# The start of an audio tower kernel: order of loads, split of the patch weights, place of the other weights

## The edit

Samples of block 0 are loaded first, then the two halves of the patch weights, then the three embedding constants, which get a semaphore of their own. The patch weights are split half by half of the outputs, and the first embedding waits tap by tap. The splits of W_in, the products with W_out, and the constants of A_log move from ahead of body 0 into body 0 on ScalarE and VectorE, at given places between the block work. W_out is loaded into the buffer of the experts' second weights (`w2raw`) rather than one of its own, and the experts' first load waits until it was read. Cut to its core:

```diff
@@ loads
+            load_x(0, 0)
             for c in range(2):
                 sp.dma_start(wtraw[:, c, :], tok_W[c * DH:(c + 1) * DH, :]).then_inc(c_wt[c], 16)
-            load_x(0, 0)
+            for dst, src in ((tokb, tok_b), (gamma, tok_gamma), (beta, tok_beta)):
+                sp.dma_start(dst[:, :], src.partition_broadcast(T)).then_inc(c_tok, 16)
             load_x(1, 1)
             sp.dma_start(wiraw[:, :, :], W_in.rearrange("(c p) k -> p c k", p=DH)).then_inc(c_wi, 16)
-            for dst, src in ((tokb, tok_b), (gamma, tok_gamma), (beta, tok_beta), (dtb, dt_bias),
-                             (alog, A_log)):
+            for dst, src in ((dtb, dt_bias), (alog, A_log)):
                 sp.dma_start(dst[:, :], src.partition_broadcast(T)).then_inc(c_const, 16)
-            sp.dma_start(woraw[:, :, :], W_out.rearrange("(c p) d -> p c d", p=128)).then_inc(c_const, 16)
+            sp.dma_start(w2raw[:, :, :], W_out.rearrange("(c p) d -> p c d", p=128)).then_inc(c_const, 16)
...
                 if piece(g - 1):
+                    if isinstance(g, int) and g == 1:
+                        sp.wait_ge(v_wo, NC)
                     need(sp, p_w1, 2 * (g - 1))
                     load_experts(g - 1)
@@ ScalarE
+            high(0, 0)
+            for c in range(2):
+                for r in range(PL // 2):
+                    act.wait_ge(t_wt, c * (PL // 2) + r + 1)
+                    ac.activation(WT[:, 2 * r:2 * r + 2, c * DH:(c + 1) * DH], weight_half(r, c),
+                                  ACT.Copy).then_inc(a_wt, 1)
@@ ScalarE, body
                     high(2 * g + 2, 0)
+                if isinstance(g, int) and g == 0:
+                    act.wait_ge(c_wi, 16)
+                    ac.activation(WIh[:, :, :], wiraw[:, :, :], ACT.Copy).then_inc(a_wi, 1)
...
                     add_skip(g, 0)
+                if isinstance(g, int) and g == 0:
+                    ac.activation(WDT[:, :, :], wiraw[:, :, WI - H:WI], ACT.Copy).then_inc(a_wi, 1)
+                    act.wait_ge(c_const, 16 * CONSTS)
+                    act.wait_ge(v_alog, 1)
+                    ac.activation(expa[:, :], alogc[:, :], ACT.Exp).then_inc(a_expa, 1)
                 if live(g + 1):
                     high(2 * g + 3, 1)
+                if isinstance(g, int) and g == 0:
+
+                    act.wait_ge(v_wi, 1)
@@ VectorE
+            low(0, 0)
+            for c in range(2):
+                for r in range(PL // 2):
+                    dve.wait_ge(a_wt, c * (PL // 2) + r + 1)
+                    half = bank[WBANK[r]][:, 0:2 * DM].rearrange("p (t c d) -> p t c d", t=2, c=2)[:, :, c, :]
+                    ve.tensor_tensor(WT[:, 2 * r:2 * r + 2, DM + c * DH:DM + (c + 1) * DH], half,
+                                     WT[:, 2 * r:2 * r + 2, c * DH:(c + 1) * DH].bitcast(F32),
+                                     ALU.subtract).then_inc(v_wt, 1)
@@ VectorE, body
                     norm_a(g, 0)
+                if isinstance(g, int) and g == 0:
+                    dve.wait_ge(c_const, 16 * CONSTS)
+                    ve.tensor_scalar(alogc[:, :], alog[:, :], LOG_MAX, None, ALU.min).then_inc(v_alog, 1)
...
+                if isinstance(g, int) and g == 0:
+                    dve.wait_ge(a_wi, 1)
+                    ve.tensor_tensor(WIl[:, :, :], wiraw[:, :, :], WIh[:, :, :].bitcast(F32), ALU.subtract)\
+                      .then_inc(v_wi, 1)
                 if live(g):
                     norm_a(g, 1)
-
-            low(0, 0)
-            dve.wait_ge(a_wi, 1)
-            ve.tensor_tensor(WIl[:, :, :], wiraw[:, :, :], WIh[:, :, :].bitcast(F32), ALU.subtract)\
-              .then_inc(v_wi, 1)
-            dve.wait_ge(c_const, 16 * CONSTS)
-            ve.tensor_scalar(alogc[:, :], alog[:, :], LOG_MAX, None, ALU.min).then_inc(v_alog, 1)
-            for c in range(NC):
-                ve.tensor_scalar(WO[:, c, :], woraw[:, c, :], rmsw[:, c:c + 1], None, ALU.mult)\
-                  .then_inc(v_wo, 1)
-            dve.wait_ge(a_expa, 1)
-            ve.tensor_scalar(rate[:, :], expa[:, :], 1.0 / RATE_UNIT, None, ALU.mult).then_inc(v_wo, 1)
+                if isinstance(g, int) and g == 0:
+                    for c in range(NC):
+                        ve.tensor_scalar(WO[:, c, :], w2raw[:, c, :], rmsw[:, c:c + 1], None, ALU.mult)\
+                          .then_inc(v_wo, 1)
+                    dve.wait_ge(a_expa, 1)
+                    ve.tensor_scalar(rate[:, :], expa[:, :], 1.0 / RATE_UNIT, None, ALU.mult)\
+                      .then_inc(v_wo, 1)
+                    dve.wait_ge(v_wo, NC + 1)
+
+                    dve.wait_ge(a_wi, 2)
@@ TensorE
+            turn_x(0, 0, 0)
+            for c in range(2):
+                pe.wait_ge(c_wt[c], 16)
+                for r in range(PL // 2):
+                    if c == 0 and WBANK[r] < 2:
+                        pe.wait_ge(v_xl, WBANK[r] + 1)
+                    if c == 1:
+                        pe.wait_ge(v_wt, r + 1)
+                    for t in range(2):
+                        by_tap = wtraw[:, c, :].rearrange("p (f t) -> p t f", t=PL)
+                        last = te.transpose(bank[WBANK[r]][:, (2 * t + c) * DH:(2 * t + c + 1) * DH],
+                                            by_tap[:, 2 * r + t, :], ident[0:DH, 0:DH])
+                    last.then_inc(t_wt, 1)
...
                 for t in range(*taps):
+                    if isinstance(k, int) and k == 0 and t % 2 == 0:
+                        pe.wait_ge(v_wt, PL // 2 + t // 2 + 1)
@@ TensorE, body
-                if live(g):
+                if isinstance(g, int) and g == 0:
+                    embed(0, 0, (0, 10))
+                    turn_x(1, 1, 0)
+                    embed(0, 0, (10, PL))
+                elif live(g):
                     embed(2 * g, 0)
```

More of the change, by code:

```diff
@@ L203, in audio_tower @@
         wiraw = sb("wiraw", [DH, 2, WI], stack=raw)
-        woraw = sb("woraw", [128, NC, DM], stack=raw)
         raw.close()
@@ L268, in audio_tower @@
         bIn = (bP[0], bP[1], bP[0], bP[1], bY[0], bY[1], bP[0])
+        c_tok = sem("c_tok")
         c_const = sem("c_const")
@@ L356, in audio_tower @@
         PO, PO_RR, PO_R = 3, 1, 3
-        CONSTS = 17
+        CONSTS = 14
+        WBANK = (2, 0, 1, 3, 4, 5, 6, 7)
         PIECES = 2 * NE
@@ L666, in raw_weights_read @@
         def raw_weights_read(eng):
[L668 to L671, removed]
+            eng.wait_ge(t_wt, PL)
         def bodies(eng, body, first, end, last):
@@ L723, in _ @@
                 sp.dma_start(cw[:, 1:CH, :], conv_w[0:DI, :].rearrange("(c p) k -> p c k", p=128))\
-                  .then_inc(c_const, 16)
+                   .then_inc(c_const, 16)
                 sp.dma_start(cb[:, 0:1], conv_b[DI:DI + 128].rearrange("(p a) -> p a", a=1))\
-                  .then_inc(c_const, 16)
-                sp.dma_start(cb[:, 1:CH], conv_b[0:DI].rearrange("(c p) -> p c", p=128)).then_inc(c_const, 16)
+                   .then_inc(c_const, 16)
+                sp.dma_start(cb[:, 1:CH], conv_b[0:DI].rearrange("(c p) -> p c", p=128))\
+                   .then_inc(c_const, 16)
                 sp.dma_start(rmsw[:, :], rms_w.rearrange("(c p) -> p c", p=128)).then_inc(c_const, 16)
@@ L731, in _ @@
                     sp.dma_start(Dc[half * HD:(half + 1) * HD, :],
-                                 D.rearrange("(c a) -> a c", a=2)[half, :].partition_broadcast(HD))\
-                      .then_inc(c_const, 16)
+                                  D.rearrange("(c a) -> a c", a=2)[half, :].partition_broadcast(HD))\
+                       .then_inc(c_const, 16)
                 for c in range(2):
                     sp.dma_start(WgT[:, c, :], Wg[:, c * DH:(c + 1) * DH].rearrange("e p -> p e"))\
-                      .then_inc(c_const, 16)
+                       .then_inc(c_const, 16)
             w1_t = W1.rearrange("e (c p) f -> (e c) p f", p=DH)
@@ L802, in _ @@
             raw_weights_read(pool)
+            pool.wait_ge(c_tok, 48)
             def root_a(q, j):
@@ L916, in _ @@
             ac = nc.scalar
[L918 to L922, removed]
             def high(k, j):
@@ L927, in high, with weight_half @@
                     ac.activation(xTh[:, j, h * 512:(h + 1) * 512], bT[h][:, :], ACT.Copy).then_inc(a_xh, 1)
+            high(0, 0)
+            def weight_half(r, c):
+                return bank[WBANK[r]][:, 0:2 * DM].rearrange("p (t c d) -> p t c d", t=2, c=2)[:, :, c, :]
+            for c in range(2):
[3 more added lines that the diff above has]
+                                  ACT.Copy).then_inc(a_wt, 1)
             def add_skip(q, j):
@@ L1021, in body @@
                     add_skip(g, 0)
+                if isinstance(g, int) and g == 0:
[3 more added lines that the diff above has]
+                    ac.activation(expa[:, :], alogc[:, :], ACT.Exp).then_inc(a_expa, 1)
                 if live(g + 1):
                     high(2 * g + 3, 1)
-            high(0, 0)
```

(28 more changed lines are left out.)

## The program it belongs to

```python
patches = x[:, idx, :]                       # 31 patches of 16 samples, stride 8
h = einsum('bnk,dk->bnd', patches, W) + b    # patch embedding, 2048 -> 192
h = layernorm(h) * gamma + beta
def mixer(u):                                # u = layernorm(h)
    xn = layernorm(u) * ln_w + ln_b
    z, xBC, dt = split(xn @ W_in)            # 192 -> 902
    xBC = silu(causal_conv(xBC, 4 taps)); dt = softplus(dt + dt_bias)
    y = state_space_scan(xBC, exp(-dt * exp(A_log))) + D * xh
    return rmsnorm(y * silu(z)) * rms_w @ W_out + u
h = h + mixer(layernorm(h))
h = h + moe(layernorm(h))                    # 3 experts, top 1 for each sequence
```

## The kernel as it stood

| | |
|---|---|
| median of 3 runs | 396.95 us (395.75 to 401.08) |
| profiled execution, its own time | 398.61 us |
| its span | 396.9 us |
| mean granted clock of TensorE | 0.872 |
| TensorE matmul busy | 328.5 us (83%) |
| VectorE busy | 253.7 us (64%) |
| ScalarE busy | 173.3 us (44%) |
| GpSimd busy | 197.3 us (50%) |

### Its profile

How to read it: one execution, slowest core, us unless ns; L and a number is a source line. 1 busy time by engine, 2 the same in 40 slices (tenths; PEclk the granted TensorE clock), 3 DMA queues, 4 the chain that set the end, 5 groups by cost and what they waited for, 6 DMA issues and landing times.

```text
span 396.9 us, 8178 instructions
## 1 busy us (share of the span) xinstructions
PE 328.5 (83%) x2236; PEld 307.5 (77%) x2237; DVE 253.7 (64%) x776; ACT 173.3 (44%) x373; POOL 197.3 (50%) x353
## 2 busy tenths in 40 slices
PE   2839898999989999999999599762149999999981
PEld 2839797989979989899889499562039988888981
DVE  1725577879979979889799763525224555655652
ACT  1702374675755746746637435000024433334430
POOL 2004437558558476486494701300253776676533
PEclk9978888999989989999999655565559999999998
DMA  7732004041150330410200000000111111111000
GB/s 211 184 106 81 27 15 160 2 129 46 29 165 4 87 105 6 132 53 16 70 2 26 1 17 11 2 19 9 39 32 31 32 38 39 28 28 37 19 20 20
DMA packets 16616, 20.62 MB, mean 52 GB/s; under 512 B 7046, under 2 KB 12820, under 8 KB 16396
## 3 DMA queue, kind: packets, MB, share of 16 engines
q1 hardware_dynamic: 12556, 17.15, 15.0%
q0 software_dynamic: 4032, 3.12, 3.4%
HBM read 16.83 MB, written 3.25 MB: 51 GB/s over the span
## 4 chain that ended last, share of the span: by engine, by line
PE 28%; POOL 22%; issue 17%; DVE 14%; DMA 9%; SPq 5%; POOLq 2%; DVEq 1%; ACT 1%; ACTq 0%
DMA hid<-hrow 6%; PE bank L1455 5%; PE bank L1403 4%; POOL rows L426 4%; PE bank L613 3%; SPq L716 2%; PE bank L643 2%; DMA rows<-hid,idg 2%; DVE acc L1245 2%; POOL out L437 2%; POOL rs L833 2%; POOL h L818 2%; POOL h L817 2%; PE bank L1401 2%; PE bank L1521 2%
## 5 line engine op out<-in xcount | busy, mean ns | idle before, releaser
L1403 PE MATMUL bank<-WT,xTh 128*124 128x384 f32 x256 | 82.1, 378 | 0.1
L1401 PE MATMUL bank<-WT,xTl 128*124 128x192 f32 x240 | 62.9, 262 | 0.0
L1403 PEld LDWEIGHTS bank<-WT,xTh 128*124 128x124 f32 x256 | 50.3, 196 | 0.3 <-issue 0.3
L1245 DVE SCALAR_TENSOR_TENSOR acc<-taps,cw,acc 128x240 f32<-128x240 f32 (+2 forms) x96 | 44.7, 466 | 5.5 <-ACT acc L980 5.5
L1401 PEld LDWEIGHTS bank<-WT,xTl 128*124 128x124 f32 x240 | 47.5, 198 | 0.0
L643 PE MATMUL bank<-W2s,hTh 128*124 x108 | 34.2, 365 | 6.3 <-DVE hTl L577 6.3
L1455 PE MATMUL bank<-xnh,WIh 96*128 96x248 f32 x112 | 34.4, 307 | 0.5 <-DVE xnl L1158 0.3
L1455 PE MATMUL bank<-xnh,WIl 96*128 96x248 f32 x112 | 33.5, 299 | 0.0
L1455 PE MATMUL bank<-xnl,WIh 96*128 96x248 f32 x112 | 33.5, 299 | 0.0
L426 POOL DMA_INDIRECT rows<-hid,idg x18 | 25.8, 1435 | 12.2 <-issue 12.2
L437 POOL DMA_INDIRECT out<-res,ids x18 | 24.6, 1369 | 13.6 <-issue 13.6
(11 more groups left out here) (194 smaller groups left out, 887.9 us busy)
## 6 DMA issues: line engine op xcount, KB each, us to landing
xraw<-in_x SPq DMA_DIRECT2D x16, 512.0 KB, 4.9
w1raw<-in_L_ffn_W SPq DMA_DIRECT2D x6, 288.0 KB
w2raw<-in_L_ffn_W SPq DMA_DIRECT2D x6, 288.0 KB, 5.3
wtraw<-in_L_tok_W SPq DMA_DIRECT2D x2, 768.0 KB, 7.1
hid<-hrow SPq DMA_DIRECT2D x16, 94.0 KB
wiraw<-in_L_attn_W_in SPq DMA_DIRECT2D x1, 676.5 KB, 11.7
CT<-BC SPq DMA_DIRECT2D x8, 62.0 KB, 5.5
woraw<-in_L_attn_W_out SPq DMA_DIRECT2D x1, 288.0 KB
```

The lines of the kernel that those rows point to most:

```text
L1245: st.did(ve.scalar_tensor_tensor(a[:, :, back * SB:T], p[:, :, 0:T - back * SB], cw[:, i, TAPS - 1 - back:TAPS - back], a[:, :, back * SB: ...
L1401: te.matmul(bE[0:T, DM:2 * DM], lo[:, t % ST, w], WT[:, t, 0:DM], start=False, stop=False, skip_group_check=True)
L1403: last = te.matmul(bE[0:T, 0:2 * DM], hi[:, t % ST, w], WT[:, t, :], start=(t == 0), stop=(t == PL - 1), skip_group_check=True)
```

## A guess before measuring

The prediction took two waits at the start, for the constants and block 2's turn, then VectorE's normalizations, as the bound. Terms of -1.2 and +1.1 us gave -0.1 us: 396.8 us, 394.8 to 399.0 in 8 of 10 cases.

## Measured

Run time went up by 0.77%.

The changed kernel is slower by 0.8%: the ratio to the kernel before is 1.0077 (95% interval 1.0045 to 1.0110), which is 3.1 us of 397.2 us. The medians of 20 runs each are 401.59 us (397.85 to 406.86) and 397.23 us (394.69 to 401.08); some runs are over 1.5% longer than their kernel's fastest, at a lower granted clock, and the ratio leaves these out (6 of the changed kernel's 20) while the medians do not.

What follows compares the result with a forecast made beforehand.

Steps and rivals of the forecast that it cites:

- the gain of 1.2 us at the turn of block 2: Start, TensorE: block 2's samples land before 29.19 us, so its turn starts 0.9 to 1.7 us earlier, say 1.2 us.
- the cost of the remainder: VectorE, between block 1's statistics and normalization: W_in's remainder, 2.03 us less 0.94 us idle, costs 1.1 us.
- the first embedding's lead: Start, TensorE: the first embedding may be done some microseconds earlier, most of it not on the path.
- The products with W_out and the rate: VectorE, body 0: products with W_out and constants of A_log fall into waits for GpSimd and cost nothing.
- W_out's place in the experts' buffer: Experts' weight buffer: W_out there delays a load that has time; no cost in the sum.
- The sum at the turn of group 0's norms: Start's chain up to group 0: -1.2 us for block 2 plus 1.1 us for the remainder, -0.1 us in all.
- The prediction's own way to a slower time: Start: block 2 lands only when it was turned before, W_in's remainder shows in full, 2.0 us on top: 399.0 us.
- the pipeline passes a shift on to the end: From group 0's projection on: a shift in the start reaches the kernel's end; assumed, no size given.
- the rival account: Start, posed with the experiments: TensorE's longer idle stretch, later samples and lower clock cost the time; ratio stays 1.006 to 1.010; no chance given.

## Looking back

### Why the prediction was wrong

The prediction was 396.8 us, no change to speak of; the kernel became slower by 0.77%, some 3.1 us. The main cause is the place of the remainder of W_in on VectorE: in the changed kernel it holds up GpSimd's small operations in the middle of the chain of normalizations, and GpSimd's addition of 0.19 us lasts 1.90 us. By itself this costs 1.67 of the 2.04 us by which the norms of group 0 are turned later. With the remainder alone moved into an idle stretch of VectorE the changed kernel took 0.9987 (0.9956 to 1.0018) of the time before; with the remainder alone put late in the kernel before, that kernel took 1.0047 (1.0012 to 1.0082). Two terms of the prediction's sum failed: the gain of 1.2 us at the turn of block 2, which was 0.0 us, and the cost of the remainder, 1.1 us, which was 1.67 us.

- That the first embedding's lead is not on the path was right. TensorE finished it some 2.6 us earlier, and block 2 was still turned at 29.22 us rather than 29.19, block 0 normalized at 32.46 rather than 32.40 us. With the samples of block 2 issued ahead of the small constants, block 0 was normalized at 23.23 us and the ratio was 0.9956 (0.9916 to 0.9995): they bounded this start.
- That block 2's turn would begin 1.2 us earlier failed, and this is the larger error. The step assumed that its samples are issued at the same time as before, since loads and bytes are the same; they were issued at 22.77 us rather than 21.64, after issues that took longer in the new order, and landed 6.40 us later, at 29.17 us. Issued at 21.64 us they would have landed at 28.04 us by estimate, with the same 6.40 us, so the later issue took the whole gain.
- The remainder was priced at its 2.0 us less the 0.94 us in which VectorE was idle there: 1.1 us. This step failed in its mechanism. In that idle time VectorE waits for GpSimd, and GpSimd did not get on: its addition lasted 1.90 us rather than 0.19, until VectorE's subtraction was done. So the wait was not free time; the cost was 1.67 us.
- The Trainium skill, SBUF — State Buffer, section "Who interferes with whom", says that a VectorE instruction with two SBUF inputs contends with a GpSimd instruction that reads SBUF, and calls the pair of ports that the two engines share an exclusive lock. The trace agrees: VectorE's subtraction of two SBUF tiles ran from 37.87 to 39.86 us, and the addition, begun at 38.02 us, ended at 39.92 us. With the remainder put behind the normalization of block 1, GpSimd's multiplication lasted 2.33 us instead, against 0.61.
- The products with W_out and the rate "cost nothing" in the prediction, as they fall into waits for GpSimd. They cost 0.28 us: the rate, 0.17 us before, took 0.56 us and ended at 42.48 us, as GpSimd's addition of beta did (42.45 us).
- That W_out's place in the experts' buffer delays a load that has time fits: the products were done by 42.0 us, and the next load into that buffer was issued at 60.2 us.
- The sum at the turn of group 0's norms: forecast -0.1 us, measured 45.17 - 43.13 = +2.04 us. Of the miss of 2.1 us the block 2 term makes 1.2 us, the remainder 0.6 us and the products 0.3 us.
- The prediction's own way to a slower time, nothing gained at block 2 and the remainder in full, 2.0 us on top, is what the start did. Its 399.0 us still fell short, as 2.0 us at the norms stand against 3.1 us at the end.

That the pipeline passes a shift on to the end was assumed. It fits the runs of equal clock: a straight line through each kernel's times against their mean granted clock, over the runs that the ratios count, reads at 0.880 by estimate 397.6 us for the kernel before (32 runs), 399.4 us for the changed one (14), 397.9 us for the changed one with the remainder early (12) and 400.2 us for the kernel before with the remainder late (10), each to some 0.3 us. That is 1.8 us for the change, close to the 2.0 us at the norms, and 0.3 us with the remainder early, close to the 0.28 us of the products. The remainder alone put late comes to 2.6 us, more than its 1.67 us in the chain, and that difference stays open. What the ratio has beyond this is not settled: the runs before that it counts against have no clock on record, and the others were taken with the experiments.

A drop of the clock is seen in the profiled execution. The shift there is 1.83 us at the mean square of the fifth group (198.76 against 196.93 us), a step late in the group's mixing, and 3.08 us at that of the sixth (225.60 against 222.52 us); between them TensorE's granted clock was at its lower level (half speed, 1.2 rather than 2.4 GHz) for part of 195 to 205 us, a mean of 0.66 against 1.00 before. The windows of the kernel before and of the changed one (stretch, length, busy time of PE, PEld, DVE, ACT and POOL, granted clock, DMA share, GB/s):

```profile
195.00:205.00 10.00, 9.46 (x80) 8.72 (x81) 8.59 (x23) 4.24 (x8) 8.74 (x13) 1.00 0.01 2
```

```profile
195.00:205.00 10.00, 9.10 (x43) 8.03 (x42) 6.39 (x18) 3.83 (x8) 8.27 (x14) 0.66 0.01 2
```

The profiled execution with the remainder behind the normalization of block 1 had the same 45.17 us at the norms, a clock of 1.00 in this stretch and a span of 396.9 us rather than 399.7. So such drops of the clock come in some executions and not in others; whether the changed kernel has more of them, and why, is open. That the start's longer idle stretch of TensorE costs the time, the rival account, falls: with the remainder early that stretch was still there (9.27 us, against 9.02), and the loss was not.

### What to carry to other kernels

An engine's idle time inside a chain is free for other work only if the engine that it waits for can still run; here a VectorE subtraction of two SBUF tiles took GpSimd's 0.19 us addition to 1.90 us, so work of this kind belongs where GpSimd has nothing on the chain. The same 2 us of work, moved into 9 us in which VectorE waited for a load, cost nothing that the runs show. When work is moved out of the way of a wait, look for the next wait behind it, and for when that load is issued: a lead of 2.6 us for one block was worth nothing while the next block's samples were issued behind all the small constants.

### What the runs showed that was not expected

- Reordering the same loads shifted the issue of a later one from 21.64 to 22.77 us. The issue of one load lasted from 0.3 to several microseconds (alog 3.46 us, W_out 2.77 us), and which of them lasted long changed with the order: beta took 4.57 us before and 0.46 us after.
- With the remainder in the chain or out of it, the second embedding ended some 1.5 us earlier or later with the moment at which TensorE's clock came back to 2.4 GHz (mean 1.00 or 0.56 in 33 to 36 us), and the later stretch from 45 to 53 us did not follow it in one way: after 1.00 it had 0.58, after 0.56 it had 1.00, and after 0.62, in the kernel before with the remainder late, 0.53. An event time of a single execution that moved by 1 to 2 us says little by itself in this kernel.
